# Group norm of a fused RWKV and attention kernel: computed without turning the data, on centred values

## Chip, cores and metric

One core of a Trainium2 chip runs the whole program. The metric is the device time of one execution in microseconds. The kernel before takes 3113.78 us (median of three runs, 3111.29 to 3114.4). All data is 32-bit float.

## What is computed

Four layers act on x of 8 batches, 256 tokens and 512 channels: an RWKV block (L0), a latent cross attention with an MLP (L1), a second RWKV block (L2) and a cross attention (L3). The change touches the RWKV blocks. Cut to what matters:

```python
def _block(x, state, ...):                       # 32 heads of 16 channels
    xa = _ln(x, ln1_w, ln1_b)
    sx = concatenate([state[:, 1:2] - xa[:, :1], xa[:, :-1] - xa[:, 1:]], axis=1)
    xxx = tanh((xa + sx * maa_x) @ maa_w1).reshape(b, l, 5, 32)
    xxx = einsum('blfd,fde->blfe', xxx, maa_w2)
    xk, xw, xv, xr, xg = xa + sx * (maa_stack + xxx)          # one per field
    w = exp(-exp(time_decay + tanh(xw @ td_w1) @ td_w2))      # decay, td_w1 is 512 x 64
    r, k, v = xr @ Wr.T, xk @ Wk.T, xv @ Wv.T
    g = silu(xg @ Wg.T)
    # scan over tokens, per head; s is 16 x 16 and starts with the state's heads
    a = k_t[:, None] * v_t[None, :]
    out_t = r_t @ (u * a + s);  s = a + w_t[:, None] * s
    m = out.mean(-1, keepdims=True)                           # over the 16 channels of a head
    va = ((out - m) ** 2).mean(-1, keepdims=True)
    og = (out - m) / sqrt(va + 1e-05) * gn_w + gn_b
    x1 = x + og * g @ Wo.T
    xc = _ln(x1, ln2_w, ln2_b)
    ...
    return x1 + sigmoid(xr2 @ Wfr.T) * (square(relu(xk2 @ Wfk.T)) @ Wfv.T)
```

## The kernel before

`four_layers` (line 1898) calls the layers one after the other; `rwkv_layer` (line 267) is called twice. Inside it each engine has its own program, and all of them run the same pipeline of steps (`pipeline`, line 256): t = -2 to 8, with t = 2 to 5 in a hardware loop of two rounds. Step t runs the scan of batch t, prepares batch t + 1 (jobs A_...), starts batch t + 2 (F_...), computes the group norm and output product of batch t - 1 (C_...) and the feed-forward part of batch t - 2 (D_...). A step has 16 slots g, one for each group of four of a head's 16 value channels in each of four blocks of 128 key channels.

In slot g the scan goes like this. SP (SyncE, which issues the DMAs) loads v, spread over partitions, into one of eight ring buffers; GpSimd (POOL) multiplies it by k (`drive`, line 930); VectorE (DVE) runs two scans with the decay (line 1120) and multiplies by r (line 1125), or POOL does that for six of the sixteen groups (line 953); TensorE (PE) sums over the key channels by a product with a 0/1 matrix, four products 32 columns wide (`reduce_heads`, line 697, "head sum" below), two slots later. After each fourth group DVE adds uv and writes oP (`read_o`, line 1129), which holds o with channels on partitions. For its scans DVE needs the decay of the block in PSUM; ACT (ScalarE) copies it there in slots 0, 4, 8 and 12 (`next_decay`, line 865, `next_r`, line 875).

The dense jobs are put between these by hand-written tables: PE_SLOTS, ACT_SLOTS, DVE_SLOTS and POOL_SLOTS (line 64 on) list which job each engine does in which slot, the _LAST tables do so for t = 7 and the _END tables for t = 8. Each engine works strictly through its list. All dense results go to two PSUM buffers D[0] and D[1], given out in turn by the table BUFFER (line 41); before a job PE waits (`free`, line 542) until the last user of its buffer has been read, as EVACUATED (line 50) names it. The order on PE in a full step, with the buffer:

A_XK 0, G_PG 1 (g product) | D_XT 0, A_PK 1 (k product), C_OT 0 | | D_FR 1 | A_XV 0 | D_FK 1 | A_XW 0 | A_PV 1 (v product), C_GNT 0 | | D_FV 1, A_XR 0, A_PD1 1, C_WO 0 | | A_PD2 1 | A_PR 0 (r product), A_XG 1 | F_XT 0, A_CF 1 | | F_W1 0. A bar is the start of a slot, ahead of which stands that slot's head sum. Guest products (keys and values of the attention layers) come in some slots as well and use another bank.

The jobs that matter here:
- F_W1 multiplies by w1; ACT makes eight tanhs of it (line 802). A_XK, A_XV, A_XW, A_XR and A_XG (line 573) each turn one field of it into a mix: PE, then a multiply on DVE (line 1100) and an addition on POOL (line 928).
- F_XT turns the normalised x of line 743 to channels on partitions (line 554); ACT and DVE form sx and the mix from it (lines 790, 798, 1084, 1087).
- A_PD1 (line 633): the decay's first product, td1 with 64 columns, and the g field's part of w1 with 32, alternating over four blocks. ACT makes tanhs of it (lines 814, 817).
- A_CF (line 643): the term u r k summed over each head and multiplied by v on DVE (uv, line 1112).
- G_PG: ACT makes tanh (line 834), DVE multiplies (line 1103).
- The group norm: C_OT (line 600) multiplies oP, as the stationary operand, by the matrix `centre`: this turns it to tokens on partitions, puts the channels of a head side by side and subtracts the head's mean. ACT squares it (line 782); DVE's V_ROOT sums 16 neighbours (line 1022), scales and adds eps (line 1025) and finds the inverse root from a shifted exponent with three Newton steps (lines 999 to 1014); DVE's C_OT multiplies (line 1068). C_GNT turns it back (eight transposes, line 554), ACT applies gn_w and gn_b (line 785), DVE multiplies by g (line 1075). C_WO is the output product, and DVE adds it to x (line 1080, x_mid).
- D_XT, D_FR, D_FK, D_FV: the feed-forward part; D_FR is followed by a tanh on ACT (line 772, semaphore gate2), D_FV by two operations on DVE (lines 1059, 1062, x_new). A_PD1 uses D_FV's buffer, so it waits for x_new.

In the prologue `load_ahead` loads w2 and the weights Wk, Wv, td1, Wr and Wg, and `derive` (line 976) makes constants on DVE, counted by the semaphore `ready`, for which PE and ACT wait at the start.

## Time and profile before

| | |
|---|---|
| median of three runs | 3113.78 us |
| the profiled execution | 3117.37 us |
| its span, first to last instruction | 3115.6 us |
| mean granted clock of PE | 0.955 |
| PE busy | 2767.4 us, 89% |
| PE's weight loads, beside it | 1778.4 us, 57% |
| DVE, POOL, ACT busy | 54%, 36%, 30% |
| layer 0 | about 0 to 1012 us |
| latent layer | to about 2047 us |
| layer 2 (the second RWKV) | to about 3010 us |

Busy time is that in which at least one instruction of the engine runs. Each 32-bit product shows as two records of MATMUL; a transpose as one. The granted clock is given as a share of 2.4 GHz; 0.5 is 1.2 GHz. A wait is the idle time of an engine ahead of an instruction, with the instruction that ended it.

### The profile page before, as it was taken

Reading aid. Unit: us, or ns where it says so; the run is one execution under the profiler, and the core shown is the slowest. Engines: PE = TensorE matmul, PEld = TensorE weight load, DVE = VectorE, ACT = ScalarE, POOL = GpSimd, SP = SyncE. Lnnn points to the kernel's source line nnn. Section 1 sums busy time; section 2 is a strip of 40 time slices with the busy share of each in tenths; the row PEclk is TensorE's granted clock in tenths of the full one; section 3 lists DMA queues with packets and bytes.
Section 4 is the critical chain, followed back from the end, with each engine's and each line's share of the span. In section 5 each row is a group of like instructions: output and inputs, shape, how many; then the busy total and the mean of one; then the engine's idle time right before and its main releaser. Section 6 shows DMA issues by size and latency. Waiting matters only on the chain. (4 is left out here: it accounts for less than half of the span.)

```text
span 3115.6 us, 38429 instructions
## 1 busy us (share of the span) xinstructions
PE 2767.4 (89%) x13736; PEld 1778.4 (57%) x13736; DVE 1687.1 (54%) x2496; ACT 938.0 (30%) x1807; POOL 1117.3 (36%) x879
## 2 busy tenths in 40 slices
PE   5889999999798789999999999867889989997977
PEld 3456566556455466666656756535555655664545
DVE  1576787777652333434334334214777777787612
ACT  1223223322222334425334334112232232232222
POOL 1666665766440000000000000015675657565400
PEclk9989999999899899999999999988999999998989
DMA  4455444444521400000000000044444444454224
GB/s 168 150 146 145 109 130 117 119 113 117 149 70 62 184 23 16 14 30 15 16 29 1 30 23 1 7 169 113 129 138 115 123 120 115 107 129 145 70 88 155
DMA packets 136764, 288.25 MB, mean 93 GB/s; under 512 B 10992, under 2 KB 54000, under 8 KB 135552
## 3 DMA queue, kind: packets, MB, share of 16 engines
q1 hardware_dynamic: 136576, 285.74, 31.9%
q8 instruction: 118, 1.93, 0.3%
q14 instruction: 70, 0.57, 0.1%
HBM read 241.70 MB, written 44.02 MB: 92 GB/s over the span
## 5 line engine op out<-in xcount | busy, mean ns | idle before, releaser
L1120 DVE TENSOR_TENSOR_SCAN r_ring<-V,r_ring 128x512 f32<-128x512 f32 x512 | 594.6, 1207 | 160.3 <-ACT V L865 149.1
L939 POOL TENSOR_TENSOR r_ring<-r_ring,r_kT 128x1020 f32<-128x1020 f32 x256 | 602.5, 2353 | 0.0
L953 POOL TENSOR_TENSOR r_ring<-r_ring,r_rT 128x1024 f32<-128x1024 f32 x96 | 225.9, 2354 | 228.7 <-DVE r_ring L1120 228.7
L928 POOL TENSOR_TENSOR r_m<-r_m,r_ext 128x1024 f32<-128x1024 f32 x80 | 173.9, 2174 | 304.2 <-DVE r_m L1100 304.2
L1590 POOL TENSOR_TENSOR l_xnew<-l_xtok,l_b 128x512 f32<-128x512 f32 x16 | 19.9, 1266 | 703.9 <-DMA x_after<-l_xnew 662.4
L1304 PE MATMUL D<-l_xnT,l_w 128*128 128x256 f32 x1024 | 239.0, 388 | 12.1 <-ACT l_xnT L1571 6.0
L1382 PE MATMUL D<-l_w,l_hidden 128*128 128x512 f32 x512 | 232.1, 598 | 0.8 <-DVE l_hidden L1646 0.8
L1304 PEld LDWEIGHTS D<-l_xnT,l_w 128*128 128x128 f32 x1024 | 191.9, 192 | 64.2 <-issue 25.3
L1517 ACT ACTIVATE l_probs<-l_probs,l_small 128x512 f32<-128x512 f32 x256 | 182.4, 713 | 119.3 <-DVE l_small L1623 116.9
L1125 DVE TENSOR_TENSOR r_ring<-r_ring,O 128x1024 f32<-128x1024 f32 x160 | 195.3, 1221 | 13.4 <-ACT O L875 7.9
L710 PE MATMUL O<-r_ring,red 128*32 128x256 f32 x2048 | 166.2, 399 | 29.6 <-POOL r_ring L953 22.2
L1618 DVE CUSTOM_DVE_ANT_0 l_probs<-V,l_maskb 128x512 f32<-128x512 f32 x128 | 88.2, 689 | 187.7 <-PE V L1322 171.9
L578 PE MATMUL D<-r_th,r_w 64*128 64x256 f32 x768 | 120.6, 436 | 53.9 <-ACT r_th L802 37.3
L1335 PEld LDWEIGHTS D<-ident,l_probs 128*128 128x128 f32 x1024 | 122.6, 145 | 72.7 <-issue 40.7
L1335 PE MATMUL D<-ident,l_probs 128*128 128x128 f32 x1024 | 138.9, 281 | 27.3 <-DVE l_ring L1631 22.0
L1382 PEld LDWEIGHTS D<-l_w,l_hidden 128*128 128x128 f32 x512 | 92.7, 190 | 117.6 <-issue 116.4
L561 PE MATMUL D<-r_m,r_wk 128*128 128x256 f32 x512 | 120.0, 394 | 24.4 <-DVE r_gT L1103 17.3
L1100 DVE TENSOR_TENSOR r_m<-D,r_sx 128x1024 f32<-128x1024 f32 x80 | 97.2, 1215 | 67.8 <-PE D L578 67.8
L561 PE MATMUL D<-r_m,r_wg 128*128 128x256 f32 x512 | 132.8, 424 | 0.0
L578 PEld LDWEIGHTS D<-r_th,r_w 64*128 64x128 f32 x768 | 72.5, 202 | 105.0 <-issue 44.9
L1527 ACT ACTIVATE l_ring<-D 128x1024 f32<-128x1024 f32 x64 | 65.5, 1024 | 210.8 <-PE D L1335 210.8
L561 PEld LDWEIGHTS D<-r_m,r_wk 128*128 128x128 f32 x512 | 99.6, 197 | 43.9 <-DVE r_gT L1103 21.4
(208 smaller groups left out, 4770.7 us busy)
## 6 DMA issues: line engine op xcount, KB each, us to landing
r_ring<-v_rows SPq DMA_DIRECT2D x256, 512.0 KB
x_after<-r_xr SPq DMA_DIRECT2D x16, 512.0 KB, 6.9
l_w<-in_l_w SPq DMA_DIRECT2D x2, 4096.0 KB, 25.3
v_rows<-r_vb SPq DMA_DIRECT2D x256, 31.9 KB
r_xin<-in_x SPq DMA_DIRECT2D x8, 512.0 KB, 7.9
r_gc<-in_ctxT SPq DMA_DIRECT2D x8, 512.0 KB, 10.9
r_xr<-in_x SPq DMA_DIRECT2D x8, 512.0 KB, 7.9
l_xtok<-x_after SPq DMA_DIRECT2D x8, 512.0 KB, 3.7
```

The costliest lines, as they stand in the source:

```text
L561: m = pe.matmul(dst[:, o, :], wt[:, c, o * P:(o + 1) * P], x[:, c, :], start=(c == 0), stop=(c == NC - 1))
L578: m = pe.matmul(dst[:, 2 * half + i, :], w2[rows, f, i * P:(i + 1) * P], th[rows, f, :], start=True, stop=True)
L710: m = pe.matmul(O[32 * q:32 * q + 32, :], red[:, jg, :], ring[g % RING][:, q, :], start=(jg == 0), stop=(jg == 3))
L928: pool.tensor_tensor(m, m, ext[:, :, 1:T + 1], ALU.add).then_inc(s["mixed"], 1)
L939: pool.tensor_tensor(kv[:, :, 1:T], kv[:, :, 1:T], kT[parity][:, c:c + 1, 0:T - 1].broadcast_to([P, 4, T - 1]), ALU.mult).then_inc(s["kv"], 1)
L953: pool.tensor_tensor(ring[g % RING][:, :, :], ring[g % RING][:, :, :], rT[st.parity][:, g // 4:g // 4 + 1, :].broadcast_to([P, 4, T]), ALU ...
L1120: dve.tensor_tensor_scan(half, wrep[:, :], half, 0.0, ALU.mult, ALU.add)\
L1125: dve.tensor_tensor(ring[g % RING][:, :, :], ring[g % RING][:, :, :], r_now.unsqueeze(1).broadcast_to([P, 4, T]), ALU.mult).then_inc(s["rs ...
L1304: m = pe.matmul(dst, wt[:, c, o * P:(o + 1) * P], x[:, c, :], start=(c == 0), stop=(c == NC - 1))
L1335: m = pe.transpose(turned[:, kt, i, :], probs[p % 2][2 * pair + i][:, kt * P:(kt + 1) * P], ident[:, :])
L1382: x = pe.matmul(mlp_bank if st.this else rows1[tt], hidden[:, c, tt * P:(tt + 1) * P], w2[:, c, :], start=(c == 0), stop=(c == NF - 1))
L1517: act.activation(p_[:, :], p_[:, :], ACT.Exp, bias=neg[:, 4 * tt + at:4 * tt + at + 1], scale=1.0 / DH, accum_out=total[:, tt * NH + h:tt ...
```

## The change

The output channels of v are put in state order and centred over each head ahead of the layer: Wv comes as rows (WvT), PE multiplies it by `centre`, and ACT copies the result to wv. The start states are centred once by DVE. As the scan is linear in v and the state, o then has mean zero over each head, and only the variance is missing: ACT squares oP, PE multiplies by a matrix of means (`mean`, 128 x 128), ACT makes exp(-0.5 ln(va + eps)), and DVE multiplies o by it and by gn_w / 2, adds gn_b / 2 and multiplies by g, everything with channels on partitions. Wg's columns, Wo's rows, gn_w and gn_b are put in state order by the host's layout. V_ROOT and C_GNT are gone. With one job less, the turn of the two buffers changes from D_FV on. A_PD1 writes in groups of 32 columns. Some waits for `ready` move to later places, and POOL waits for the centred states.

```diff
-BUFFER = {A_XK: 0, G_PG: 1, D_XT: 0, A_PK: 1, C_OT: 0, D_FR: 1, A_XV: 0, D_FK: 1, A_XW: 0, A_PV: 1, C_GNT: 0, D_FV: 1,
-          A_XR: 0, A_PD1: 1, C_WO: 0, A_PD2: 1, A_PR: 0, A_XG: 1, F_XT: 0, A_CF: 1, F_W1: 0}
-LAST_BUFFER = {G_PG: 1, D_XT: 0, C_OT: 1, D_FR: 0, C_GNT: 1, C_WO: 1, D_FK: 0, D_FV: 1, E_XT: 0, E_FK: 1, E_FR: 0}
-END_BUFFER = {D_FV: 1, C_OT: 0, C_GNT: 0, C_WO: 0, E_XT: 1, E_FK: 0, E_FR: 1, E_FV: 0}
-
-BEHIND = {**{j: 2 for j in (D_XT, D_FR, D_FK, D_FV)}, **{j: 1 for j in (C_OT, C_GNT, C_WO)}, G_PG: 0,
+LAST_JOBS = (G_PG, D_XT, C_OT, D_FR, C_WO, D_FK, D_FV, E_XT, E_FK, E_FR)
+END_JOBS = (C_OT, D_FV, C_WO, E_XT, E_FK, E_FR, E_FV)
+BUFFER = {A_XK: 0, G_PG: 1, D_XT: 0, A_PK: 1, C_OT: 0, D_FR: 1, A_XV: 0, D_FK: 1, A_XW: 0, A_PV: 1, D_FV: 0, A_XR: 1,
+          A_PD1: 0, C_WO: 1, A_PD2: 0, A_PR: 1, A_XG: 0, F_XT: 1, A_CF: 0, F_W1: 1}
...
+END_BUFFER = {C_OT: 1, D_FV: 0, C_WO: 1, E_XT: 0, E_FK: 1, E_FR: 0, E_FV: 1}
...
-             C_OT: ("gn_scaled", 1, 1), D_FR: ("gate2", 1, 1), A_XV: ("shift_mixed", 5, 2), D_FK: ("relu", 1, 1),
-             A_XW: ("shift_mixed", 5, 3), A_PV: ("v", 1, 1), C_GNT: ("gated", 1, 1), D_FV: ("x_new", 1, 1),
+             C_OT: ("log_var", 1, 1), D_FR: ("gate2", 1, 1), A_XV: ("shift_mixed", 5, 2), D_FK: ("relu", 1, 1),
...
+PE_SLOTS = [[A_XK, G_PG], [D_XT, A_PK], [C_OT], [D_FR], [A_XV], [D_FK], [A_XW], [A_PV], [],
             [D_FV, A_XR, A_PD1, C_WO], [], [A_PD2], [A_PR, A_XG], [F_XT, A_CF], [], [F_W1]]
-ACT_SLOTS = [[], [G_PG, D_XT], [A_PK, C_OT], [D_FR], [], [D_FK], [], [A_PV, C_GNT], [], [], [A_PD1], [A_PD2],
+ACT_SLOTS = [[], [G_PG, D_XT], [V_SQUARE, A_PK, C_OT], [], [D_FR], [D_FK], [], [A_PV], [], [], [A_PD1], [A_PD2],
              [A_PR, V_NORM2], [V_LN1], [F_XT], [F_W1]]
-DVE_SLOTS = [[A_XK], [G_PG, D_XT], [], [V_ROOT, C_OT], [A_XV], [], [A_XW], [], [C_GNT], [D_FV, A_XR],
+DVE_SLOTS = [[A_XK], [G_PG, D_XT], [], [], [C_OT, A_XV], [], [A_XW], [], [], [D_FV, A_XR],
...
-                    load("weights_a", (wk, "Wk"), (wv, "Wv"), (td1, "td1"), (wr, "Wr"), (wg, "Wg"))
+                    load("weights_a", (wk, "Wk"), (td1, "td1"), (wr, "Wr"), (wg, "Wg"))
...
+                        for i in range(2):
+                            sp.dma_start(v_rows_of[i], w["WvT"].rearrange("(o p) n -> p o n", p=P)[:, 2 * i:2 * i + 2, :])\
+                                .then_inc(s["weights_v"], 16)
...
-                        pe.wait_ge(s["o_read"], up_to(n, NC, NC))
-                        for tt in range(TT):
-                            for c in range(NC):
-                                m = pe.matmul(dt_[:, tt, c * P:(c + 1) * P], oP[:, c, tt * P:(tt + 1) * P], centre[:, :],
-                                              start=True, stop=True)
-                    elif j == C_GNT:
-                        pe.wait_ge(s["gn_scaled"], up_to(n, 1, 1))
-                        m = transposes_cm(dc, tm(c1))
+                        pe.wait_ge(s["squared"], up_to(n, 1, 1))
+                        for c in range(NC):
+                            m = pe.matmul(dc[:, c, :], mean[:, :], cm(c0)[:, c, :], start=True, stop=True)
...
-                            pe.matmul(dt_[of_decay, 0, 0:T], td1[:, c, :], cm(mixed_in(st, 2))[:, c, :],
-                                      start=(c == 0), stop=(c == NC - 1))
+                            for half in range(2):
+                                rows = slice(DM * half, DM * half + DM)
+                                pe.matmul(dt_[rows, 0, 0:T], td1[:, c, rows], cm(mixed_in(st, 2))[:, c, :],
+                                          start=(c == 0), stop=(c == NC - 1))
...
+                        if st.first_t == -1:
+                            pe.wait_ge(s["ready"], up_to(layer, PREPARED, PREPARED))
...
+                def centre_v_weights():
+
+                    pe.wait_ge(s["weights_v"], up_to(layer, 32, 32))
+                    for i, dst in enumerate(centred_out):
+                        for half in range(2):
+                            rows = slice((2 * i + half) * P, (2 * i + half + 1) * P)
+                            for o in range(NC):
+                                m = pe.matmul(dst[:, half, o * P:(o + 1) * P], v_rows_of[o // 2][:, o % 2, rows],
+                                              centre[:, :], start=True, stop=True)
+                        m.then_inc(s["wv_made"], 1)
...
-                        pe.wait_ge(s["ready"], up_to(layer, 14, 14))
                     if st.first_t == -1:
-                        pe.wait_ge(s["weights_a"], up_to(layer, 16 * 6, 16 * 6))
+                        pe.wait_ge(s["weights_a"], up_to(layer, 16 * 5, 16 * 5))
+                        pe.wait_ge(s["wv_centred"], up_to(layer, 2, 2))
...
+                                if (st.first_t, j) == (-2, F_XT):
+                                    centre_v_weights()
...
+                        if j == V_SQUARE and st.mid:
+                            n = st.n(1)
+
+                            wait(act, s["x_mid"], up_to(n, 1, 0))
+                            if products and st.first_t == 1:
+                                act.wait_ge(s["prod_stored"], 16 * 4)
+                            act.wait_ge(s["o_read"], up_to(n, NC, NC))
+                            act.activation(cm(c0), oP[:, :, :], ACT.Square).then_inc(s["squared"], 1)
...
-                        act.activation(tm(c0), dt_[:, :, :], ACT.Square).then_inc(s["squared"], 1)
-                    elif j == C_GNT:
-                        for c in range(NC):
-                            m = act.activation(dc[:, c, :], dc[:, c, :], ACT.Identity,
-                                               bias=par[:, GNB, c:c + 1], scale=par[:, GNW, c:c + 1])
-                        m.then_inc(s["gn_affine"], 1)
+                        act.activation(cm(c1), dc, ACT.Ln, bias=k["eps"][:, 0:1]).then_inc(s["log_var"], 1)
+                        act.wait_ge(s["log_var"], up_to(n, 1, 1))
+                        act.activation(c1[:, :], c1[:, :], ACT.Exp, scale=-0.5).then_inc(s["inv_dev"], 1)
...
+                        if st.first_t == -2:
+                            for i in range(2):
+                                act.wait_ge(s["wv_made"], up_to(layer, 2, i + 1))
+                                act.activation(wv[:, 2 * i:2 * i + 2, :], centred_out[i], ACT.Copy)\
+                                   .then_inc(s["wv_centred"], 1)
...
+                    if st.first_t == -1:
+                        pool.wait_ge(s["s0_centred"], CENTRED)
...
+                def centre_states():
+
+                    heads = s0[:, :, :, :].rearrange("p b c j -> p (b c) j")
+                    dve.tensor_reduce(s0_mean, heads, AX, ALU.add).then_inc(s["s0_centred"], 1)
+                    dve.wait_ge(s["s0_centred"], 1)
+                    dve.tensor_scalar(s0_mean, s0_mean, -1.0 / S, None, ALU.mult).then_inc(s["s0_centred"], 1)
+                    dve.wait_ge(s["s0_centred"], 2)
+                    dve.tensor_tensor(heads, heads, s0_mean.unsqueeze(2).broadcast_to([P, B * NC, S]), ALU.add)\
+                       .then_inc(s["s0_centred"], 1)
...
-                        dve.wait_ge(s["hrs"], up_to(n, ROOT_STEPS, ROOT_STEPS))
-                        if in_step(st.first_t, D_XT):
-                            dve.wait_ge(s["dense"], st.job(D_XT))
-                        dve.tensor_tensor(c1[:, :].rearrange("p (h j) -> p h j", j=S),
-                                          dt_[:, :, :].rearrange("p s (h j) -> p (s h) j", j=S),
-                                          hrs.unsqueeze(2).broadcast_to([P, TT * NC * HT, S]),
-                                          ALU.mult).then_inc(s["gn_scaled"], 1)
-                    elif j == C_GNT:
-                        dve.wait_ge(s["gn_affine"], up_to(n, 1, 1))
+                        dve.wait_ge(s["inv_dev"], up_to(n, 1, 1))
+                        for c in range(NC):
+                            m = dve.scalar_tensor_tensor(out=cm(c1)[:, c, :], in0=oP[:, c, :], scalar=derived[:, 4, c:c + 1],
+                                                         in1=cm(c1)[:, c, :], op0=ALU.mult, op1=ALU.mult)
+                        m.then_inc(s["gn_scaled"], 1)
+                        dve.wait_ge(s["gn_scaled"], up_to(n, 1, 1))
                         dve.wait_ge(s["g"], up_to(n, 1, 1))
-                        dve.scalar_tensor_tensor(out=cm(c0), in0=dc, scalar=0.5, in1=gT[1 - q][:, :, :],
-                                                 op0=ALU.mult, op1=ALU.mult).then_inc(s["gated"], 1)
+                        for c in range(NC):
+                            m = dve.scalar_tensor_tensor(out=cm(c0)[:, c, :], in0=cm(c1)[:, c, :],
+                                                         scalar=derived[:, 5, c:c + 1], in1=gT[1 - q][:, c, :],
+                                                         op0=ALU.add, op1=ALU.mult)
+                        m.then_inc(s["gated"], 1)
...
-                        if st.mid:
-                            dve.wait_ge(s["dense"], st.job(C_OT))
...
+        "c_mean": (same / S)[of_state][:, of_state].astype(np.float32),
+        "c_centre": (np.eye(P) - same / S)[of_state][:, of_state].astype(np.float32),
```

The functions inverse_root and the branch V_ROOT of DVE, and the branches C_GNT of PE, ACT and DVE, are deleted; the tables for t = 7 and 8 change in the same way as those shown, with V_SQUARE ahead of C_OT on ACT.

## Rows read from the trace of the kernel before

**Rows 1.** The page's part 1: busy us (share), count of instructions.
```profile
PE 2767.4 (89%) x13736; PEld 1778.4 (57%) x13736; DVE 1687.1 (54%) x2496; ACT 938.0 (30%) x1807; POOL 1117.3 (36%) x879
```

**Rows 2.** One step's window: length, busy us by engine, PE clock, DMA share, GB/s.
```profile
503.40:608.60 105.20, 97.34 (x524) 64.11 (x520) 80.50 (x95) 30.63 (x58) 65.56 (x52) 0.96 0.46 116
```

**Rows 3.** PE's waits over the run: us in total, times, longest.
```profile
PE D L554 <- ACT r_xin L743: 44.5, 13, 17.2
PE D L578 <- ACT r_th L802: 37.3, 14, 3.3
...
PE D L561 <- DVE r_gT L1103: 17.3, 14, 2.4
...
PE D L578 <- DVE r_c L1068: 7.7, 11, 1.9
...
PE D L578 <- DVE r_c L1075: 2.7, 2, 1.3
```

**Rows 4.** Window of A_CF's products, columns as in rows 2.
```profile
596.74:600.07 3.33, 3.33 (x10) 2.21 (x9) 1.83 (x3) 2.96 (x6) 3.33 (x2) 0.53 0.48 123
```

**Rows 5.** The page's part 5, g's products: busy, mean ns, idle before.
```profile
L561 PE MATMUL D<-r_m,r_wg 128*128 128x256 f32 x512 | 132.8, 424 | 0.0
```

**Rows 6.** PE timeline, A_PD1 and C_WO: start, length, line [idle before, releaser].
```profile
568.31 0.65 PE L636 MATMUL D<-r_m,r_td 128*64 128x256 f32 x2 [1.51 <-DVE r_xr L1062]
...
572.81 7.13 PE L569 MATMUL D<-r_wo,r_c 128*128 128x512 f32 x16
```

**Rows 7.** PE timeline of the latent layer, products 32 columns wide.
```profile
1064.01 1.93 PE L1353 MATMUL O<-l_ring,l_v 128*32 128x256 f32 x32
```

**Rows 8.** PE timeline, C_GNT and a head sum.
```profile
554.50 1.04 PE L554 MATMUL D<-ident,r_c 128*128 128x128 f32 x8
555.47 0.64 PE L710 MATMUL O<-r_ring,red 128*32 128x256 f32 x8
```

**Rows 9.** PE timeline, C_OT and a guest product.
```profile
626.25 1.95 PE L605 MATMUL D<-centre,r_oP 128*128 128x128 f32 x16
...
628.70 1.99 PE L652 MATMUL V<-r_gc,r_gw 128*128 128x256 f32 x8
```

**Rows 10.** DVE timeline, four multiplies, then V_ROOT's start and C_OT.
```profile
622.48 1.65 DVE L1052 SCALAR_TENSOR_TENSOR r_e<-D,r_derived,r_e 128x255 f32<-128x255 f32 x4
...
631.41 1.21 DVE L1022 TENSOR_REDUCE r_small<-r_c 128x64 f32<-128x1024 f32 x1
...
638.14 1.23 DVE L1068 TENSOR_TENSOR r_c<-D,r_small 128x1024 f32<-128x1024 f32 x1 [0.19 <-DVE r_small L1014]
```

**Rows 11.** PE timeline, A_XK, G_PG and A_PK at the entry of step 3.
```profile
398.14 1.30 PE L578 MATMUL D<-r_th,r_w 64*128 64x256 f32 x8 [2.72 <-ACT r_th L802]
399.37 8.65 PE L561 MATMUL D<-r_m,r_wg 128*128 128x256 f32 x32
...
410.39 7.17 PE L561 MATMUL D<-r_m,r_wk 128*128 128x256 f32 x32 [0.78 <-DVE r_gT L1103]
```

**Rows 12.** DVE timeline, same stretch: uv, reading of o, g's multiply.
```profile
396.12 1.22 DVE L1112 TENSOR_TENSOR r_uv<-D,r_vb 128x1024 f32<-128x1024 f32 x1
...
408.66 0.42 DVE L1138 TENSOR_TENSOR r_oP<-O,r_uv 128x256 f32<-128x256 f32 x1 [1.90 <-PE O L710]
409.12 1.22 DVE L1103 SCALAR_TENSOR_TENSOR r_gT<-r_gT,D 128x1024 f32<-128x1024 f32 x1
```

**Rows 13.** PE timeline, F_W1 in layer 0's prologue.
```profile
25.34 3.75 PE L621 MATMUL D<-r_xin,r_w 128*128 128x256 f32 x8 [6.25 <-DVE r_xin L1087]
```

**Rows 14.** Line 1536: duration ns min/median/max, first and last start.
```profile
L1536 ACT ACTIVATE l_hidden<-l_hidden x16: 1910/1911/1916, 1168.7 to 2015.2; 128x2048 f32<-128x2048 f32 x16
L1536 ACT ACT_TABLE_LOAD  x15: 1283/1283/1283, 1167.4 to 1983.6; - x15
```

**Rows 15.** ACT timeline, D_FR's tanh and the copy of the decay.
```profile
638.36 1.02 ACT L772 ACTIVATE r_e<-D 128x1024 f32<-128x1024 f32 x1 [7.16 <-PE D L569]
639.28 0.60 ACT L865 ACTIVATE V<-r_decay 128x512 f32<-128x512 f32 x1
```

More of the change, by code:

```diff
@@ L60 @@
 FIELDS = (0, 2, 1, 3)
-(V_LN2, V_NORM2, V_LN1, V_ROOT, V_SCALE, V_READ_O, GUEST) = range(100, 107)
-PE_SLOTS = [[A_XK, G_PG], [D_XT, A_PK, C_OT], [], [D_FR], [A_XV], [D_FK], [A_XW], [A_PV, C_GNT], [],
+(V_LN2, V_NORM2, V_LN1, V_SQUARE, GUEST) = range(100, 105)
+PE_SLOTS = [[A_XK, G_PG], [D_XT, A_PK], [C_OT], [D_FR], [A_XV], [D_FK], [A_XW], [A_PV], [],
             [D_FV, A_XR, A_PD1, C_WO], [], [A_PD2], [A_PR, A_XG], [F_XT, A_CF], [], [F_W1]]
-ACT_SLOTS = [[], [G_PG, D_XT], [A_PK, C_OT], [D_FR], [], [D_FK], [], [A_PV, C_GNT], [], [], [A_PD1], [A_PD2],
+ACT_SLOTS = [[], [G_PG, D_XT], [V_SQUARE, A_PK, C_OT], [], [D_FR], [D_FK], [], [A_PV], [], [], [A_PD1], [A_PD2],
@@ L67 @@
              [A_PR, V_NORM2], [V_LN1], [F_XT], [F_W1]]
-DVE_SLOTS = [[A_XK], [G_PG, D_XT], [], [V_ROOT, C_OT], [A_XV], [], [A_XW], [], [C_GNT], [D_FV, A_XR],
+DVE_SLOTS = [[A_XK], [G_PG, D_XT], [], [], [C_OT, A_XV], [], [A_XW], [], [], [D_FV, A_XR],
              [V_LN1, C_WO, V_LN2], [], [], [A_PR, A_XG], [F_XT], [A_CF]]
 POOL_SLOTS = [[A_XK], [], [], [], [A_XV], [], [A_XW], [], [], [], [A_XR, V_LN2], [V_LN1], [], [A_XG], [], []]
-PE_LAST = [[G_PG], [D_XT], [C_OT], [], [D_FR], [C_GNT], [C_WO, D_FK], [], [], [D_FV], [E_XT], [], [E_FK], [E_FR],
+PE_LAST = [[G_PG], [D_XT], [C_OT], [], [D_FR], [], [C_WO, D_FK], [], [], [D_FV], [E_XT], [], [E_FK], [E_FR],
@@ L72 @@
            [], []]
-ACT_LAST = [[], [G_PG, D_XT], [C_OT], [], [D_FR], [C_GNT], [], [], [D_FK, V_NORM2], [], [], [E_XT], [], [E_FK],
+ACT_LAST = [[], [G_PG, D_XT], [V_SQUARE, C_OT], [], [D_FR], [], [], [], [D_FK, V_NORM2], [], [], [E_XT], [], [E_FK],
             [E_FR], []]
-DVE_LAST = [[], [G_PG], [D_XT], [V_ROOT, C_OT], [], [], [C_GNT], [], [C_WO], [V_LN2], [D_FV], [], [E_XT], [], [], []]
+DVE_LAST = [[], [G_PG], [D_XT], [], [C_OT], [], [], [], [C_WO], [V_LN2], [D_FV], [], [E_XT], [], [], []]
@@ L752, in dense @@
                             act.wait_ge(s["zeros"], up_to(layer, 5, 5))
-                            act.wait_ge(s["ready"], up_to(layer, 14, 14))
                         if j == V_NORM2 and st.mid:
@@ L973, in prepare @@
                     made[0] += 1
-                    dve.wait_ge(s["ready"], up_to(layer, 14, made[0]))
+                    dve.wait_ge(s["ready"], up_to(layer, PREPARED, made[0]))
                 def derive():
```

94 lines of the change are left out of this document (37 added, 57 removed).

## The prediction

> **What bounds the kernel now.** I read the busy shares first: TensorE (PE) is busy for 2767 us of 3116 [rows 1]. Then I took one step of the eight-batch pipeline, between two starts of A_XK: 105.2 us, PE 97.3, DVE 80.5, ScalarE (ACT) 30.6, GpSimd (POOL) 65.6, DMA share 0.46 [rows 2]. There are sixteen such steps, eight in each RWKV layer; the latent and cross layers are not touched. So in a step PE sets the time, by its work and by about 8 us in which it stands. The list of PE's waits says for what [rows 3]: the x to be turned (44.5 us over the run, 17.2 of it the start), the tanh behind F_W1 (37.3), g's multiply (17.3), and the group norm's lines 1068 and 1075 (7.7 and 2.7). The clock is a further term: after such a wait PE often runs slow. In the stretch behind the 2.4 us wait for x the granted clock is 0.53, so nearly all of it at 1.2 GHz, and A_CF's four products with a head sum fill 3.3 us [rows 4]. Over the run the g products are busy 132.8 us, mean 424 ns [rows 5], where 16 products as long as A_PK's 7.17 [rows 11] would be 115: 18 us lost.
>
> **The change part by part**, in microseconds.
>
> *Decay product (A_PD1), 16 times.* Eight products, alternately 64 and 32 columns wide, run one behind the other from 568.31 to 572.81: 4.50, or 0.56 each [rows 6]. Afterwards twelve products of 32 columns stand in three column groups. How 32-wide products share the array is seen in the latent layer: sixteen of them in four groups, with 256 moving columns and accumulation as here, last 1.93 [rows 7], 0.48 for a round of four. Four rounds of three should cost the same 1.9. The other near row is a head sum, four products in 0.64 [rows 8], which makes 2.6 with nothing overlapped between rounds. I take 2.1, nearer the latent row, since there too rounds follow at once: gain 2.4, bounds 1.9 and 2.6; 16 times, 38. If the groups did not overlap at all, 12 x 0.56 = 6.8 would make it 2.3 worse per step.
> The Trainium skill (TensorE: Matmul & The Clock Gate, "Measured speedup vs the span model") gives three column tiles 2.38 times the speed of one; by that, an estimate, A_PD1 would take 2.8 and the sum would shrink by 12 us. The latent row shows better than that for four, 4 x 0.56 / 0.48 = 4.7 times, so the trace decides.
>
> *Back transposes (C_GNT), 16 times.* They last 1.04 [rows 8], nothing hides them, and they are gone: 16.
>
> *C_OT.* Eight products with 128 moving columns, 1.95, become four with 256; a guest product with the same four takes 1.99 [rows 9]: no gain. C_OT now waits for the square of o instead of for o. In a full step this is free, as o's last part is read ahead of g's multiply, A_PK follows on that, and A_PK is 7.2 long. Only at the two layer ends is C_OT first in PE's order; there it pays one 1.0 us activation more: -2 in all.
>
> *Buffer of D.* A_XV waited until line 1068 had read the centred data, behind 6.7 us of sum and Newton steps on DVE, 631.41 to 638.14 [rows 10]; A_XR in step 1 waited for line 1075. Now ln reads that buffer straight behind C_OT, with D_FR's product ahead of A_XV. Both waits go: 7.7 + 2.7 = 10.
>
> *The order of buffers behind F_W1, the least certain term.* Removing a job swaps the parity of the rest, so A_XK no longer shares a buffer with F_W1 and waits for two of the eight tanhs only. What is late next is A_CF's buffer: uv is made from 396.12 to 397.34, while A_XK started at 398.14 after 2.7 of wait, so its wait shrinks to about 2.0, and G_PG can start at 398.5 instead of 399.37 [rows 11, 12]. A 1.5 us wait elsewhere was followed by full speed [rows 6], so g's slow start may go. But A_PK then meets g's multiply on DVE: that engine is free at 406.76, needs 0.42 to read o and 1.22 for g, so A_PK can start at about 408.5 instead of 410.39, or at 409.4 if g stays slow [rows 11, 12]. The first gives 1.9, the second 1.0; I count 1.7 for eight of the ten steps, nothing for two that I read as not slowed: 14. At the entry of steps 0 and 1 no transposes stand between g and A_PK, and G_PG waits for the eighth tanh instead of for A_XK behind it: 1.8 each, four times, 7. At the entry of step -1 the wait for all eight tanhs, up to 3.3 [rows 3], falls to that for two, and F_W1 may find a faster clock, since the weight centring runs just ahead of it: 3.5 each, 7. Together 28; bounds 8 (DVE or POOL holds A_PK where it is) and 38.
>
> *Centring of the weights, once per layer.* Sixteen 128-column products, 3.9 by rows 9, twice that at half clock, lie between F_XT and F_W1, where PE stood 6.2 for DVE [rows 13]. Two copies on ACT fill a like hole. Cover is nearly complete: nothing, bound -2 per layer. Centring the states is three DVE operations, some 2 us, in the same hole. On SP one 1 MB load becomes two of 512 KB ahead of w2, with the same bytes in all. Moving the wait for `ready` off PE costs nothing.
>
> *Other engines.* DVE loses the sum and Newton steps, 6.7, and lines 1068 and 1075, 1.2 each, and gets eight 256-column multiplies, 3.3 by a row with four in 1.65 [rows 10]. ACT loses four affine passes and gets ln, exp and two table switches. In this trace a load lasts 1.28, and it is issued ahead of the wait of its activation: the last one of line 1536 starts at 1983.6, its activation at 2015.2 [rows 14]. So the load before ln runs while PE does C_OT, the one before D_FR's tanh during D_FR. From D_FR's end to D_FK's start PE has two head sums and A_XV, 0.6 + 1.1 + 0.6 = 2.3 (A_XK's 1.30 has the same four products, partly slow), and the tanh needs 1.0 [rows 8, 11, 15]: free even with 1.3 exposed. If loop heads reload, 4 x 1.3 at most; I take 1.
>
> Sum: 38 + 16 - 2 + 10 + 28 - 1 = 89. The profiled execution took 3117.4 (span 3115.6); that makes 3028, and the median of the runs shown lies 3.6 lower: **3025**. All lower bounds, 30 + 16 - 2 + 10 + 8 - 9 = 53, give 3061; the upper ones, 42 + 16 - 2 + 10 + 38 = 104, give 3010.
>
> **The rivals.**
> - *The chain behind F_W1 doesn't loosen.* DVE's scans, ACT's copy of the decay and POOL's multiplies run nearly without holes there; PE's gain turns into a longer wait for g. For it: DVE has 80.5 of 105, and A_PK waits for g 14 times [rows 2, 3]. Against: DVE itself stood 1.90 for a head sum of PE before 408.66 [rows 12]. Result: 20 less, 3045.
> - *The column groups don't overlap*, because the twelve products alternate between two moving tiles. Against: each product of a head sum has its own moving tile too, and four of them last 0.64 [rows 8]. Result: 38 becomes -37, 3100; half overlap gives 3063.
> - *Table switches are exposed.* If the load of D_FR's tanh starts only behind its wait and costs twice what the row shows, gate2 comes 3.6 after D_FR, 1.3 later than PE wants it, 12 to 14 times: 17 us, 3042. The Trainium skill (ScalarE: Activation LUTs, "What ACT_TABLE_LOAD costs") states 2.66 us for a switch, load and drain, and the page advises grouping by table set, which speaks against this change; this trace has a load of 1.28 and shows no drain.
> - *Slower.* The place is ACT's queue: square, ln and exp now stand ahead of the copy of the decay at slot 4, for which DVE's scans wait. Today that copy starts at 639.28 [rows 15], by my order at about 631, so up to 8 us of delay is slack. Only beyond it does every microsecond go to PE, through the head sum of group 4; to eat the 89 as well, each of sixteen steps needs 5.6 more, so over 13.6 us of delay in ACT's queue per step. With 30.6 of 105 busy [rows 2] that takes reloads at many activations. A sign would be 3125.
> - *No change.* PE's work falls by 3.4 per step, and all of it comes back as longer waits for DVE and POOL. Result 3114.
>
> **How the numbers follow.** Forecast with its bounds 0.60, chain holds 0.16, exposed tables 0.07, column groups 0.09, no change 0.03, slower 0.05. A measurement of this kernel can tell 0.2% from no change; every faster case lies beyond that. Faster 0.92, same 0.03, slower 0.05. The first three cases and half overlap span 3010 to 3063. I widen this to 3000, for slow stretches that turn fast and that I haven't counted, and to 3066; that leaves out no overlap, no change and slower, under 0.2.
>
> **What would show it.** Right: A_PD1 near 2 from its first start to C_WO's; no wait for line 1068's successor before A_XV and A_XR; the wait before A_XK near 2 or less, and g products busy near 115 rather than 132.8; a step of 99.5 instead of 105.2; about 32 table loads more on ACT and no PE wait for D_FR's tanh. Wrong: waits for g's multiply of over 35 instead of 17.3 (first rival); A_PD1 over 4 (second); D_FK waiting for ACT (third); DVE standing for ACT's copy over 8 us at slot 4 (slower).

## The result, and the profile after

The changed kernel took 3067.1 us (median of 4 runs, 3060.3 to 3071.0) beside 3113.5 for the kernel before: ratio 0.985, 95% interval 0.9831 to 0.9868. The change makes the kernel faster by 46 us, where 89 were forecast; the forecast of 3025 is missed by 42 us and the upper end of the range, 3066, by one. Measured again beside the last experiments it took 3063.2 (ratio 0.9836, 0.9815 to 0.9858), so two medians of one kernel differ by 4 us. All differences below are to be read with that. The profiled execution took 3068.0, its span is 3066.2.

The page's part 1 and g's products, which answer to [rows 1, 5]; columns as there:
```profile
PE 2709.7 (88%) x13672; PEld 1753.9 (57%) x13672; DVE 1636.8 (53%) x2390; ACT 987.1 (32%) x1811; POOL 1120.2 (37%) x879
...
L565 PE MATMUL D<-r_m,r_wg 128*128 128x256 f32 x512 | 127.6, 412 | 4.9 <-ACT r_th L825 4.9
```
Steps 4 and 5 of layer 0, from one start of A_XK to the next; columns as in [rows 2]:
```profile
482.20:581.84 99.64, 93.22 (x516) 61.85 (x513) 75.55 (x88) 32.49 (x55) 63.64 (x49) 0.96 0.45 114
581.84:679.88 98.04, 89.58 (x481) 58.24 (x481) 75.37 (x88) 34.74 (x61) 66.36 (x52) 1.00 0.49 132
```
Step 4 came down from 105.2 [rows 2] to 99.6, as forecast, and step 5 from 102.8 to 98.0. But step 3, which ends at the edge of the hardware loop, only fell from 105.3 to 102.8; the three together fell by 4.3 each, not by the 5.7 of the forecast. Where the rest is missing shows when the profiled executions are cut at the starts of g's products. The last column is worked out from the terms of the prediction; for steps 0 to 6 of a layer they are 7 times 2.4 for the decay product, 6 times 1.04 for the transposes, 5 for the two waits and 10.5 for A_XK:

| stretch, us | before | after | fell by | forecast |
|---|---|---|---|---|
| layer 0 up to g of step 0 | 103.5 | 93.0 | 10.5 | 6 |
| steps 0 to 6, layer 0 | 710.5 | 684.8 | 25.7 | 38.5 |
| step 7 and the end of layer 0 | 198.3 | 205.6 | -7.3 | 1 |
| latent layer, and layer 2 up to g of step 0 | 1123.8 | 1120.5 | 3.3 | 6 |
| steps 0 to 6, layer 2 | 709.2 | 681.2 | 28.0 | 38.5 |
| step 7 and the end of layer 2 | 178.1 | 186.6 | -8.5 | 1 |
| cross layer | 92.2 | 94.5 | -2.3 | 0 |

So about 23 us are missing in steps 0 to 6 and 18 behind them, where the kernel became slower. In other words: PE's busy time fell by 57.7 us, but the time in which it stands did not fall, it rose from 348.2 to 356.5. PE's waits over the run, which answer to [rows 3]:
```profile
PE D L558 <- ACT r_xin L759: 56.7, 14, 16.5
PE O L724 <- POOL r_ring L976: 35.8, 16, 6.6
...
PE O L724 <- DVE r_oP L1146: 11.9, 2, 5.9
PE D L582 <- DVE r_uv L1122: 10.5, 8, 1.4
...
PE D L608 <- ACT r_c L771: 6.1, 4, 1.8
```
The waits for the old lines 1068 and 1075 are gone, and with them the 37.3 us before A_XK, which now waits 10.5 for the u v product and 3.5 for a tanh. The wait for line 976, GpSimd's product with r (its "scale" below), was 22.2 us before; in step 1 of the two layers it rose from 1.0 and 2.7 to 6.6 and 6.4. New is a wait of 5.9 us, once in each layer, for the reading of o. It lies in step 7, the last one with a scan, where the slots are others. VectorE's timeline there:
```profile
815.84 2.34 DVE L1130 TENSOR_TENSOR_SCAN r_ring<-V,r_ring 128x512 f32<-128x512 f32 x2 [16.41 <-ACT V L888]
818.10 5.82 DVE L1077 SCALAR_TENSOR_TENSOR r_c<-r_oP,r_derived,r_c 128x256 f32<-128x256 f32 x4
823.96 5.87 DVE L1083 SCALAR_TENSOR_TENSOR r_c<-r_c,r_derived,r_gT 128x256 f32<-128x256 f32 x4
829.75 2.32 DVE L1130 TENSOR_TENSOR_SCAN r_ring<-V,r_ring 128x512 f32<-128x512 f32 x2
832.10 1.22 DVE L1135 TENSOR_TENSOR r_ring<-r_ring,O 128x1024 f32<-128x1024 f32 x1
833.24 0.42 DVE L1146 TENSOR_TENSOR r_oP<-O,r_uv 128x256 f32<-128x256 f32 x1
```
The new multiplies of the group norm take 11.7 us for eight: four of them 0.46 to 0.48, the other four 2.56 to 2.60. Elsewhere all are short, 3.3 for eight; line 1077 has the summary 459/479/2570 ns (least, median, most), line 1083 472/480/2600. The timeline of GpSimd in the same stretch:
```profile
818.26 2.50 POOL L976 TENSOR_TENSOR r_ring<-r_ring,r_rT 128x1024 f32<-128x1024 f32 x1 [20.88 <-DVE r_ring L1130]
820.71 0.39 POOL L958 COPY r_ring<-s 128x4 f32<-128x4 f32 x1
821.06 2.58 POOL L962 TENSOR_TENSOR r_ring<-r_ring,r_kT 128x1020 f32<-128x1020 f32 x1
823.59 0.39 POOL L958 COPY r_ring<-s 128x4 f32<-128x4 f32 x1
823.93 2.34 POOL L962 TENSOR_TENSOR r_ring<-r_ring,r_kT 128x1020 f32<-128x1020 f32 x1
826.22 0.38 POOL L958 COPY r_ring<-s 128x4 f32<-128x4 f32 x1
826.56 2.58 POOL L962 TENSOR_TENSOR r_ring<-r_ring,r_kT 128x1020 f32<-128x1020 f32 x1
```
GpSimd works without a pause, three of its four multiplies 2.50 to 2.58 instead of 2.35, its copies 0.39 instead of 0.19. One slow multiply of VectorE falls on each of these four. In the other fourteen steps GpSimd stands while the multiplies run. In a full step its list has the mix's addition next, which waits for VectorE's mix behind the multiplies, as in step 2:
```profile
314.43 2.17 POOL L951 TENSOR_TENSOR r_m<-r_m,r_ext 128x1024 f32<-128x1024 f32 x1 [6.56 <-DVE r_m L1110]
```
Step 7 prepares no further batch, so it has no mix, and GpSimd goes straight on with the scan. PE's timeline shows what it costs:
```profile
809.77 1.97 PE L608 MATMUL D<-r_c,mean 128*128 128x256 f32 x8 [1.40 <-ACT r_c L771]
...
833.72 1.08 PE L724 MATMUL O<-r_ring,red 128*32 128x256 f32 x8 [5.93 <-DVE r_oP L1146]
```
Behind that wait the granted clock over the next 8.4 us, in which C_WO runs, is 0.83: part of its products run at 1.2 GHz (1222 ns instead of 592), and it takes 8.5 us.

And ACT's timeline, where the table loads stand:
```profile
808.57 1.05 ACT L771 ACTIVATE r_c<-r_oP 128x1024 f32<-128x1024 f32 x1
809.64 1.28 ACT L803 ACT_TABLE_LOAD   x1
811.77 1.11 ACT L803 ACTIVATE r_c<-D,eps 128x1024 f32<-128x1024 f32 x1 [0.85 <-PE D L608]
812.90 1.28 ACT L805 ACT_TABLE_LOAD   x1
814.20 1.06 ACT L805 ACTIVATE r_c<-r_c 128x1024 f32<-128x1024 f32 x1
815.16 0.58 ACT L888 ACTIVATE V<-r_decay 128x512 f32<-128x512 f32 x1
```
There are 32 loads as forecast, but none before D_FR's tanh: the second stands between ln and exp, all sixteen times, ahead of the copy of the decay for which the scans wait (190.7 us over the run, 149.1 before). So my first theory was ACT's queue in steps 1 and 7; its rival was GpSimd's work beside the multiplies.

### The profile page after: what moved, and what is told of

Same layout as the page of the kernel before. It is cut to its first block and busy times, and to the rows that moved or that the text cites. A ratio compares the mean times of both kernels' runs of the same rounds, so it can differ in the third digit from the quotient of the medians.

```text
span 3066.2 us, 38055 instructions
## 1 busy us (share of the span) xinstructions
PE 2709.7 (88%) x13672; PEld 1753.9 (57%) x13672; DVE 1636.8 (53%) x2390; ACT 987.1 (32%) x1811; POOL 1120.2 (37%) x879
## 5 line engine op out<-in xcount | busy, mean ns | idle before, releaser
L1130 DVE TENSOR_TENSOR_SCAN r_ring<-V,r_ring 128x512 f32<-128x512 f32 x512 | 593.6, 1206 | 200.9 <-ACT V L888 190.7
L565 PE MATMUL D<-r_m,r_wk 128*128 128x256 f32 x512 | 120.4, 395 | 28.3 <-DVE r_gT L1113 17.1
L582 PE MATMUL D<-r_th,r_w 64*128 64x256 f32 x768 | 114.5, 417 | 24.0 <-DVE r_uv L1122 10.5
L724 PEld LDWEIGHTS O<-r_ring,red 128*32 128x32 f32 x2048 | 42.5, 109 | 160.0 <-issue 95.3
L565 PE MATMUL D<-r_m,r_wg 128*128 128x256 f32 x512 | 127.6, 412 | 4.9 <-ACT r_th L825 4.9
```

What stands on the lines that cost most here:

```text
L565: m = pe.matmul(dst[:, o, :], wt[:, c, o * P:(o + 1) * P], x[:, c, :], start=(c == 0), stop=(c == NC - 1))
L582: m = pe.matmul(dst[:, 2 * half + i, :], w2[rows, f, i * P:(i + 1) * P], th[rows, f, :], start=True, stop=True)
L724: m = pe.matmul(O[32 * q:32 * q + 32, :], red[:, jg, :], ring[g % RING][:, q, :], start=(jg == 0), stop=(jg == 3))
L1130: dve.tensor_tensor_scan(half, wrep[:, :], half, 0.0, ALU.mult, ALU.add)\
```

## The experiments

Each kernel stands as its median and ratio to the kernel before on the same chip. That kernel had medians from 3113.5 to 3118.6 us on the chips used, so a difference of medians across chips is good to about 5 us. Only the early square and the two versions built on it ran beside the control. The control is the changed kernel again.

> The kernel after the change, unchanged, on the chip and beside the runs of before of the next three, as the mark that they are set against. Both theories: within 5 us of 3067; its spread says what a difference of two medians can tell, some 5 us.

Measured: 3063.2 us (3061.2 to 3066.6).

**Step 7's multiplies through PSUM.** In step 7 alone; operands and result in short, not the code:
```
-  ACT.Exp: c1 -> c1;   multiply: oP, c1 -> c1;   multiply: c1, gT -> c0
+  ACT.Exp: c1 -> D;    multiply: oP, D  -> D;    multiply: D,  gT -> c0
```


> The kernel after the change, where in step 7 of each layer exp writes its result to the PSUM buffer that held the variance, and the two groups of multiplies keep their product there, so that each multiply reads one SBUF operand instead of two. Nothing is left out. Theory (a VectorE operation with two SBUF operands is slowed while GpSimd works): the groups that took 5.82 and 5.87 us take about 1.7 us each, as in the other steps; the head sum's wait of 5.93 us for VectorE goes or falls below 1 us, and the time falls by 8 to 14 us, to about 3056. Rival (what slows them is not the second SBUF operand but the load on GpSimd's side or on VectorE's output): they stay above 4 us a group and the time is within 2 us of after. Rival (multiplies become fast, but the chain through ACT's queue then sets the same end): multiplies fast, under 4 us gained.

Measured: 3052.9 us, ratio 0.9802 (0.9782 to 0.9823), 14 below the first median of after and 10 below the control. VectorE's and GpSimd's timelines in the same place, the second engine in the second fence:
```profile
812.53 1.64 DVE L1079 SCALAR_TENSOR_TENSOR D<-r_oP,r_derived,D 128x256 f32<-128x256 f32 x4
814.21 1.66 DVE L1085 SCALAR_TENSOR_TENSOR r_c<-D,r_derived,r_gT 128x256 f32<-128x256 f32 x4
```
```profile
812.69 2.35 POOL L977 TENSOR_TENSOR r_ring<-r_ring,r_rT 128x1024 f32<-128x1024 f32 x1 [19.14 <-DVE r_ring L1132]
814.99 0.19 POOL L959 COPY r_ring<-s 128x4 f32<-128x4 f32 x1
```
With one SBUF operand each the multiplies are as fast as elsewhere, beside the same GpSimd work, which is at its old 2.35 too. The wait for the reading of o is gone from PE's list and C_WO takes 7.13. The second group still writes to SBUF, so the output is not what slowed it. The second operand from SBUF, beside a working GpSimd, is the cause, and the first rival falls. Step 7 with the layer's end now takes 197.9 and 176.6 us in the two layers, 17.7 less than after: the loss of 15.8 there, in the table above, is gone. The Trainium skill (SBUF — State Buffer, "SBUF: two separate sides") says so: a VectorE operation with two SBUF inputs and a GpSimd one that reads SBUF take turns at one pair of ports, and the later one waits for the whole of the other. These rows agree: the slow multiplies begin just behind a GpSimd one and end about 0.3 us behind its end (824.0 to 826.6 beside 823.93 to 826.27), and GpSimd itself hardly slows. I had not weighed that page.

**The same from the other side: the mix ahead of the multiplies**, so that GpSimd's addition runs beside them in all steps but the last.
```
-DVE_SLOTS = [[A_XK], [G_PG, D_XT], [], [], [C_OT, A_XV], ...
+DVE_SLOTS = [[A_XK], [G_PG, D_XT], [], [], [A_XV, C_OT], ...
```


> The kernel after the change, where VectorE makes the value mix of slot 4 ahead of the eight multiplies of the group norm instead of behind them, in all steps but the last. Nothing is left out. Theory (the multiplies, with two SBUF operands each, run slowly beside GpSimd): in step 1 the mix and GpSimd's scale start 3.3 us sooner, but the multiplies of 12 steps now run beside GpSimd's addition and take over 5 us for eight instead of 3.3, and the scans of slot 5 stand behind them: between 5 us faster and 20 us slower than after, and the mean of one multiply above 600 ns. Rival (only step 7's multiplies are slow, for another reason than GpSimd's work): they stay at 3.3 us for eight in the steps below 7, and the time falls by 5 to 10 us through step 1's wait of 6.6 us.

Measured: 3189.4 us, ratio 1.023 (1.0211 to 1.0249), 122 slower than after. The direction is as the theory had it; its size is far over my bound of 20. VectorE's groups of the two lines, then its timeline in step 5:
```profile
L1083 DVE SCALAR_TENSOR_TENSOR r_c<-r_c,r_derived,r_gT 128x256 f32<-128x256 f32 x64 | 83.7, 1365 | 0.6
L1077 DVE SCALAR_TENSOR_TENSOR r_c<-r_oP,r_derived,r_c 128x256 f32<-128x256 f32 x64 | 83.1, 1358 | 13.6 <-ACT r_c L805 13.6
```
```profile
646.08 1.23 DVE L1110 TENSOR_TENSOR r_m<-D,r_sx 128x1024 f32<-128x1024 f32 x1 [4.38 <-PE D L582]
647.22 5.68 DVE L1077 SCALAR_TENSOR_TENSOR r_c<-r_oP,r_derived,r_c 128x256 f32<-128x256 f32 x4
652.93 5.71 DVE L1083 SCALAR_TENSOR_TENSOR r_c<-r_c,r_derived,r_gT 128x256 f32<-128x256 f32 x4
```
A mean of 1.36 us instead of 0.61, and PE's wait for the reading of o rises from 11.9 us in 2 to 129.0 in 14. One line's order is worth more here than the whole change brought.

**ACT's queue.** Three edits. In step 1, ln and exp behind the copy of the decay:
```
+ACT_ONE[2], ACT_ONE[4] = [V_SQUARE, A_PK], [C_OT, D_FR]
```


> The kernel after the change, with ACT's queue in step 1 of each layer reordered: ln and exp stand behind the decay copy of slot 4 instead of ahead of it. Nothing is left out. Theory (ACT's queue is what step 1 lost): the decay copy that started at 210.35 us starts about 4.7 us sooner, right behind the guest read, since two loads, ln and exp (4.7 us together) no longer stand ahead of it; VectorE's scans of slot 4 and the GpSimd scale behind them follow, and TensorE's wait of 6.63 us for that scale shrinks by as much. Twice 4 to 5 us: 3058, and no less than 6 us faster than after. Rival (step 1 is held by the late rows of v and the slow clock in front, which set the end of the step whatever ACT does): within 2 us of after, 3067. Rival (multiplies, now later, hold up the value mix instead): slower by up to 5 us.

Measured: 3067.4 us, ratio 0.9844 (0.982 to 0.9867): no gain. The copy needs the read of a guest piece in front of it, which PE delivers no sooner: from the reading of k (line 830 of the changed kernel) to the copy it is 6.7 us in both kernels. The head sum's wait falls from 6.6 to 4.5 us, but A_XV then waits 3.15 for ln (at 207.75 in PE's timeline): the mix is late, as the last rival said, while the time is the first rival's. In step 7:
```
-ACT_LAST = [[], [G_PG, D_XT], [V_SQUARE, C_OT], [], [D_FR], ...
+ACT_LAST = [[], [V_SQUARE, G_PG, D_XT], [], [], [C_OT, D_FR], ...
```


> The kernel after the change, with ACT's queue in step 7 of each layer reordered: the square moves from slot 2 to slot 1, ahead of the read of the guest piece, and ln and exp move from slot 2 to slot 4, behind the decay copy. Nothing is left out. Theory (ACT's queue costs step 7 two things): the mean's wait for the square (1.40 us) goes, and the decay copy that started at 815.16 us starts some 3.5 to 4.7 us sooner, so the scans wait about 12 instead of 16.4 us; twice 4 to 5 us, 3058. Rival (the slow multiplies alone make step 7 late, and they stay slow since GpSimd works beside them): the multiplies still take 5 us or more a group, the head sum still waits 5 us or more for the sum read behind them, and the time is within 3 us of after.

Measured: 3062.1 us, ratio 0.9824 (0.9803 to 0.9845), a microsecond below the control. The scans wait 5.4 instead of 16.4, but VectorE then waits 8.61 for exp, the multiplies take 3.77 and 3.76, and PE still waits 5.33 for the reading of o. That is the rival in its time and its wait, though it had the multiplies at 5 or more: only two of the eight now fall on GpSimd's work. With the logarithm out:
```
-act.activation(cm(c1), dc, ACT.Ln, bias=k["eps"][:, 0:1])
+act.activation(cm(c1), dc, ACT.Identity, bias=k["eps"][:, 0:1])
```


> The kernel after the change with the logarithm left out: an identity with the same bias stands in its place, so the group norm's factor is exp(-(var+eps)/2) instead of 1/sqrt(var+eps), and ACT should load no table in the layers. Theory (the 32 loads of 1.28 us count only where ACT's queue is on the path: steps 1 and 7 and the ends of the layers): some 2.6 us at each of 4 steps and 2 ends, 10 to 16 us faster than after, about 3054. Rival (exposed in every step): 16 times 2.6 us, 3026. Rival (hidden everywhere): within 2 us of after.

Measured: 3067.1 us, ratio 0.9842 (0.9824 to 0.986). All 32 loads are gone and nothing is gained. So in the changed kernel the loads are hidden, and my theory of ACT's queue falls. Whether they would count once step 7's stall is gone was not run.

**The column groups**, undone in the new kernel, and put alone into the old one:
```
-for half in range(2):
-    pe.matmul(dt_[rows, 0, 0:T], td1[:, c, rows], ...)
+pe.matmul(dt_[of_decay, 0, 0:T], td1[:, c, :], ...)
```


> The kernel after the change with the decay product in its old form: 64 columns of the decay and 32 of the gate, instead of three groups of 32. Nothing is left out. Theory (TensorE works on three groups at once, and its queue is on the path there): the product goes from 1.85 back to 4.50 us in each of 16 steps, 42 us slower than after, 3109. Rival (part of the gain only moves to a wait further on, for the tanh behind it or the next head sum): 20 to 30 us slower, 3087 to 3097.

> The kernel before, with the column groups of the decay product alone; the group norm stays as it was. Nothing is left out. Theory (the column groups bring their 2.65 us a step whatever the group norm is): 42 us faster than before, 3072, so that the new group norm with all that hangs on it brought next to nothing. Rival (in the kernel before, something else is late there and takes the gain): under 30 us, above 3084.

Measured: undone 3098.4 us, ratio 0.9935 (0.9916 to 0.9954), 31 above after and 35 above the control; alone 3091.4, ratio 0.9913 (0.9893 to 0.9932), 25 below before. The profiled executions differ by more, 43 and 35, but each is at an edge of its runs. The rows are plain. PE's timeline of after, the first product of A_PD1 and C_WO behind it, answers to [rows 6]:
```profile
545.18 0.41 PE L637 MATMUL D<-r_m,r_td 128*32 128x256 f32 x2 [1.52 <-DVE r_xr L1072]
...
547.04 3.27 PE L573 MATMUL D<-r_wo,r_c 128*128 128x512 f32 x7
```
1.86 instead of 4.50: 2.65 less, 16 times, 42. Whether steps 1 and 7 hid the rest was asked in the last version below, in which step 7's stall is gone and step 1's is smaller (5.3 instead of 6.6):

> The kernel with the early square, the multiplies of step 7 through PSUM and those of step 1 in slot 3 (3038.3 us in the runs before), with the decay product in its old form of 64 and 32 columns. Nothing is left out. Theory (the product's 2.65 us in each of 16 steps are TensorE's own, and what two pairs of medians lacked of 42 us was hidden by the stalls of steps 1 and 7): 38 to 44 us slower, 3076 to 3082. Rival (some 0.9 us a step of it is taken back wherever it is put, by the waits behind the product, whatever steps 1 and 7 do): 24 to 31 us slower, 3062 to 3069.

Measured: 3065.4 us, ratio 0.9824 (0.9803 to 0.9846), 27 above that version. So three pairs of medians say 25 to 35; by the ratios to the kernel before on the same chip it is 26 or 31, 27 and 21. All lie below the 42 of the rows: a sixth to a half of it is taken back, with step 7's stall and without it. What takes it back stays open.

**The wait before A_XK**, set back to all eight tanhs:
```
-pe.wait_ge(s["tanh1"], up_to(n, 8, 2 * TURN[j] + 2))
+pe.wait_ge(s["tanh1"], up_to(n, 8, 8 if j == A_XK else 2 * TURN[j] + 2))
```


> The kernel after the change, where the first shift product (A_XK) waits for all eight tanhs instead of the first two, as it had to while it shared its buffer with the product in front. Nothing is left out. Theory (the new order of the buffers lets it start 1.8 to 3.5 us sooner, less the 1.1 us that it now waits for VectorE's u v product in 9 entries): 12 to 20 us slower than after, 3079 to 3087. Rival (VectorE's u v product or the sums behind it would hold it as long anyway): within 5 us of after.

Measured: 3079.6 us, ratio 0.9871 (0.9849 to 0.9892): 12.5 above after, 16.5 above the control. In PE's list of waits:
```profile
PE D L582 <- ACT r_th L825: 35.9, 14, 3.4
```
The wait is that of [rows 3] again, 35.9 against 37.3, and still the time rises only by 12 to 16 (by the ratios, 7 and 11). Of the 35.9 the changed kernel has 14.0 anyway, and in it g waits another 4.9 for the last tanh, which is gone here: 17 are left. Why g matters is seen in the version with the u v product earlier, below.

**Towards a better version.** With PSUM in step 7, the square there one slot sooner:
```
-ACT_LAST = [[], [G_PG, D_XT], [V_SQUARE, C_OT], ...
+ACT_LAST = [[], [V_SQUARE, G_PG, D_XT], [C_OT], ...
```


> The kernel with step 7's multiplies through PSUM, and besides in step 7 the square one slot earlier on ACT, ahead of the read of the guest piece; ln and exp stay where they are. Nothing is left out. Theory (the mean product's wait of 1.40 us for the square is TensorE's own time): 2 to 4 us faster than with the PSUM operand alone, 14 to 18 us faster than after, about 3050. Rival (the wait only moves, to the decay copy or the guest's context): as with the PSUM operand alone, 14 us faster than after.

Measured: 3044.6 us (3043.0 to 3045.5), ratio 0.9773 (0.9752 to 0.9794), 18.5 below the control beside it and 8 below the PSUM operand alone, which ran on another chip. Its rows show 2.5; the rest is not explained and may be noise. The mean's wait for the square falls from 6.1 us in 4 to 3.6 in 2, those of the layer ends. On top of it, the u v product one slot sooner:
```
-..., [A_PR, A_XG], [F_XT], [A_CF]]
+..., [A_PR, A_XG], [F_XT, A_CF], []]
```


> As the one with the early square, and besides VectorE makes the u v product one slot earlier, in slot 14 behind the mix for the next step but one instead of behind the scans of slot 15. Nothing is left out. Theory (that product is what the first shift product now waits for, since the new order of the buffers puts the two in one buffer): the waits of 12.3 us in 9 entries go, the time falls by 6 to 12 us against the one with the early square, about 3041. Rival (it then waits as long for the first tanhs, or the scans of slot 15 and with them the sum read and the head sums come later): within 3 us of it, or slower.

Measured: 3044.5 us, ratio 0.977 (0.9748 to 0.9791): nothing, as the rival said. Its list of PE's waits:
```profile
PE D L565 <- DVE r_gT L1115: 25.9, 14, 3.8
...
PE D L565 <- ACT r_th L826: 13.9, 12, 1.4
...
PE D L582 <- ACT r_th L826: 4.8, 9, 0.9
```
The u v product is gone from the list (10.0 us in 7 with the early square alone); what g's products wait for the tanh rose from 6.0 in 6 to 13.9 in 12, and A_PK's wait for g's multiply from 20.0 to 25.9. A_XK starts sooner and g, right behind it in PE's queue, shares F_W1's buffer and stands for the eighth tanh. So where g waits for that tanh, all that an earlier A_XK can bring is its own 1.1 us, with what the clock adds: over 16 entries some 18, an estimate, where that experiment gave 12 to 16.

Last, with the early square, step 1's multiplies moved out of slot 4:
```
+DVE_ONE[3], DVE_ONE[4] = [C_OT], [A_XV]
```


> As the one with the early square, and besides in step 1 the eight multiplies stand in slot 3, ahead of VectorE's wait of 10.4 us for the decay copy, instead of behind the scans of slot 4. Nothing is left out. Theory (in step 1 the multiplies stand between that copy and the mix, GpSimd's addition and scale, and the head sum that waits 6.6 us for them): they then lie in VectorE's idle time while GpSimd does little, the wait of 6.6 us falls to about 4, and the time by 3 to 5 us, about 3046. Rival (exp comes too late for slot 3, so that they hold the scans instead, or run slowly beside GpSimd's drive): no gain, or up to 8 us slower.

Measured: 3038.3 us (3031.8 to 3047.0), ratio 0.9757 (0.9732 to 0.9783), 6 below the early square, though the intervals overlap. PE's timeline in step 1 of layer 0, the control's row first, in the second fence the last version's:
```profile
213.23 1.08 PE L724 MATMUL O<-r_ring,red 128*32 128x256 f32 x8 [6.63 <-POOL r_ring L976]
```
```profile
215.94 1.08 PE L728 MATMUL O<-r_ring,red 128*32 128x256 f32 x8 [5.26 <-POOL r_ring L981]
```
The wait falls by 1.4 us here and by 1.1 in layer 2, 2.5 in all; the rest of the 6 is within what two medians can differ by. This version beats both kernels: 78 us below before, 25 below the control.

## Why the prediction was right and wrong

Right by its steps: A_PD1 went even below the 2.1 us that I took; no wait for lines 1068 and 1075; C_OT no shorter, 1.97 and 1.99 where it had 1.95; 32 loads with no wait for D_FR's tanh, and nothing lost by them. The transposes' 16 us and the 10 of the two waits were not run alone; the new group norm with all that hangs on it, which is after against the column groups alone and before against the column groups undone, brought 24 and 18. A full step, forecast at 99.5, is right for step 4, but the fall of 5.7 us was not general: steps 2 to 6 fell by 4.5 on average, steps 0 and 1 by 2.2.

Wrong, with what the runs showed in its place:
- *The eight multiplies at 3.3 us in every step.* This is the step that failed in its mechanism. I priced them ("3.3 by a row with four in 1.65") by a row of [rows 10] in which one operand comes from D, that is PSUM, and the new ones read two from SBUF; and I looked only at a full step, where GpSimd stands meanwhile; in the sum they cost nothing. In step 7 GpSimd works beside them; they take 11.7 us, and PE waits 5.9 for the reading of o behind them. With its square placed one slot late as well, step 7 costs 18.5 us by the early square against the control, of which PSUM alone gives back 10 to 14. It is also the price of none of my rivals.
- *A_XK, 28 us.* Undoing it cost 12 to 16 by the medians. By PE's timelines the way from F_W1's end to A_PK's start, added up over the 16 entries, fell from 241 to 220 us. The entries of step -1 fell by 3.1 each (I had 3.5), those of steps 0 and 1 by 1.7 on average (1.8). The eight inner ones fell by 1.2 (1.7), and the two at the loop's edge, which I had at nothing, grew by 1.6 and 0.8. What failed is "g's slow start may go": nine of sixteen g products still take 7.9 to 9.6 us instead of 7.17, and together they fell to 127.6, not 115.
- *The column groups, 38 us.* In the rows they are 42, in pairs of medians 25 to 35. The product's own time was judged well, its worth per step was not: mis-sized by some 10.
- *Step 1.* I gave it a full step's gain. By the starts of g's products it fell by 1.5 and 1.2 us in the profiled pair. VectorE's multiplies stand there between the copy of the decay and the head sum, which waits 9.3 us longer than before in the two layers together. My sign of a wait for that copy over 8 us came true there (12.8) and in step 7 (16.4), but moving ln and exp behind the copy gained nothing. Moving the multiplies gave back 2.5 by the rows, 6 by the medians; the rest is open.
- *Small:* the square makes C_OT wait 1.8 at each layer end, 3.6 where o alone had cost 1.3, so 2.3 more, close to my 2; and 1.2 to 1.4 in each step 7, which I had not counted.

The sum with what the runs showed: 27 for the column groups, 14 for A_XK, 26 for transposes and waits, 2 less for the wait for the square at the layer ends, 18 less for step 7: 47, measured 46. Two of the terms in it are only carried over from the forecast, two are known to some 5 us, and step 1's loss is in none of them, so that the agreement is in part luck. The same holds for the range: it was missed by one microsecond, and the control's 3063.2 lies inside it, while the gain is half of what was forecast.

The rivals: exposed tables, no overlap of the column groups, and no change did not come about. The chain behind F_W1 is the nearest: it did not loosen as much as I said, though through g's slow start and the loop's edge and not through the wait for g's multiply, which stayed at 17.1 us. The slower rival named ACT's queue at slot 4; the scans do wait longer there, 190.7 us against 149.1, and it costs PE nothing that the two reorderings could give back. A slower kernel was one swap away on VectorE's list: the mix ahead of the multiplies.

## What to carry to other kernels

When an edit puts an operation with two SBUF operands on VectorE, look at what GpSimd does in that stretch, in each kind of step and in the last one above all; if it works, route one operand through PSUM, or place the operation in GpSimd's idle time. A job that may start sooner is worth no more than its own length if the next in the queue still waits for the same thing. Look at the last step and the ends of a pipeline apart from its full steps: this one gained 4.5 us in each of the steps 2 to 6 and lost 8 at each layer's end. And price a gain by medians of the edit alone; a row's difference times its count was 42 us here where the medians gave 25 to 35.
